# A kernel's tail: all four residuals on GpSimd, step 6 stored by ScalarE

**Profile.** One profiled execution on the slowest core, in us unless ns is written; L12 is line 12 of the kernel. 1 busy time (PEld: TensorE's weight loads), 2 busy tenths in 40 slices (PEclk: granted clock), 3 DMA queues, 4 the chain that ended last, 5 costly groups with the idle time before them and its releaser, 6 DMA issues.

```text
span 220.7 us, 2782 instructions; the slowest of 8 cores (219.1 to 220.7 us)
## 1 busy us (share of the span) xinstructions
PE 212.5 (96%) x957; PEld 172.3 (78%) x957; DVE 143.9 (65%) x298; ACT 94.5 (43%) x152; POOL 35.5 (16%) x58
## 2 busy tenths in 40 slices
PE   7999999999999999999999999999999999999980
PEld 5557888888889889888887888888888888788870
DVE  3635679999985684745792499526970588135983
ACT  3567768780674303453413533156212641236141
POOL 4100000314000040000040005100420023001283
PEclk9999999999999999999999999999999999999998
DMA  5899999813400033421325123350244012300023
GB/s 117 237 358 335 291 339 349 307 53 102 118 21 0 3 93 98 131 83 27 113 76 157 38 78 115 116 122 0 82 122 133 0 49 52 137 6 0 0 105 133
DMA packets 20536, 25.89 MB, mean 117 GB/s; under 512 B 2085, under 2 KB 11557, under 8 KB 20266
## 3 DMA queue, kind: packets, MB, share of 16 engines
q1 hardware_dynamic: 20370, 25.58, 37.4%
q10 hardware_dynamic: 152, 0.14, 0.2%
HBM read 18.89 MB, written 6.82 MB: 116 GB/s over the span
## 4 chain that ended last, share of the span: by engine, by line
PE 92%; POOL 2%; DVE 1%; issue 1%; ACT 1%; POOLq 1%; DVEq 0%
PE psum L503 81%; PE psum L628 2%; PE psum L586 2%; PE psum L584 2%; PE psum L585 2%; POOL y_late L1349 1%; PE psum L639 1%; PE psum L472 1%; POOL y_rstd L1320 1%; POOLq L106 1%; PE psum L640 1%; PE psum L480 0%; DVE left_lo L1009 0%; DVE w_lo_c L1018 0%; ACT x_late_hi L858 0%
## 5 line engine op out<-in xcount | busy, mean ns | idle before, releaser
L1320 POOL TENSOR_TENSOR h_rstd<-h_ve,minus_half 128x1 f32<-128x1 f32 x8 | 5.3, 662 | 94.8 <-DVE h_ve L966 94.8
L1320 POOL TENSOR_TENSOR x_rstd<-x_ve,minus_half 128x1 f32<-128x1 f32 x16 | 13.6, 848 | 32.5 <-DVE x_ve L966 32.5
L1009 DVE TENSOR_TENSOR left_lo<-xn,left_hi 128x512 fp32r<-128x512 f32 x5 | 3.5, 692 | 21.6 <-ACT left_hi L753 21.6
L790 ACT COPY psum<-bias_all 128x512 f32<-128x512 f32 x28 | 16.5, 591 | 0.8
L503 PE MATMUL psum<-w_hi,left_hi 128*128 128x512 f32 x60 | 16.7, 395 | 0.0
L503 PE MATMUL psum<-w_hi,left_lo 128*128 128x512 f32 x60 | 16.5, 391 | 0.0
L761 ACT CAST left_hi<-gate_c 128x512 fp32r<-128x512 f32 x6 | 3.7, 621 | 29.3 <-DMA gate_c<-blocks_h 29.3
L503 PE MATMUL psum<-w_lo,left_hi 128*128 128x512 f32 x60 | 16.2, 392 | 0.0
L778 ACT ACTIVATE gate_c<-psum 128x512 f32<-128x512 f32 x8 | 4.8, 599 | 24.4 <-PE psum L503 24.4
L503 PE MATMUL psum<-u_hi,left_hi 128*128 128x512 f32 x56 | 15.1, 392 | 0.0
L503 PE MATMUL psum<-u_lo,left_hi 128*128 128x512 f32 x56 | 15.1, 392 | 0.0
(11 more groups left out here) (172 smaller groups left out, 507.5 us busy)
## 6 DMA issues: line engine op xcount, KB each, us to landing
w_lo_raw<-w SPq DMA_DIRECT2D x4, 512.0 KB, 11.6
u_lo_raw<-u SPq DMA_DIRECT2D x4, 512.0 KB, 14.2
stage<-spectrum SPq DMA_DIRECT2D x2, 1024.0 KB, 17.1
blocks_x<-xn SPq DMA_DIRECT2D x7, 256.0 KB, 2.2
x<-blocks_x SPq DMA_DIRECT2D x28, 64.0 KB, 2.4
blocks_h<-gate_io SPq DMA_DIRECT2D x6, 256.0 KB, 2.1
gate_c<-blocks_h SPq DMA_DIRECT2D x24, 64.0 KB, 2.2
blocks_x<-gate_f SPq DMA_DIRECT2D x5, 256.0 KB, 2.1
```

Of the source, the lines that this page charges most:

```text
L790: act.copy(psum[:, bank_of(t, g), :], bias_all[:, g, :]).then_inc(seeded[bank_of(t, g)], 1)
L1009: dve.tensor_sub(*lo_views(left_lo[side], left_hi[side], "x", t)).then_inc(x_lo_ready, 1)
L1320: pool.tensor_tensor(r[:, t, :], ve[:, t, :], minus_half[:], ALU.pow).then_inc(ready, 1)
```

**Old kernel.**

| | us |
|---|---|
| time, median of 3 runs | 222.1 (221.99 to 222.14) |
| the profiled execution: its own time | 222.41 |
| the profiled execution: span of the slowest core (core 1) | 220.7 |
| spans of the 8 cores | 219.1 to 220.7 |
| TensorE busy | 212.5 (96% of the span) |
| VectorE busy | 143.9 (65%) |
| ScalarE busy | 94.5 (43%) |
| GpSimd busy | 35.5 (16%) |

**Task.**

```python
x = x + layernorm(lstm(layernorm(x), w, u, bias))       # x: 8 steps x 1024 x 512, f32
x = x + layernorm(ffn(layernorm(x)))                    # the ffn over the last axis, 512 wide

def lstm(...):                                          # for each of 8 steps
    g = x_t @ w + bias + h @ u                          # 512 -> 4 gates of 512
    ig, fg, og = sigmoid(g[:, :3*H]); cand = tanh(g[:, 3*H:])
    c = fg * c + ig * cand
    h = og * tanh(c)

def ffn(x, w_real, w_imag, bias):
    y = einsum(fft(x), w_real + 1j * w_imag)
    return real(ifft(y)) + bias
```

**Patch.** The residual of step 4 goes from VectorE to GpSimd, ahead of the root of step 6. Scale and offset of step 6 go from GpSimd to VectorE, between the statistics of the two halves of step 7. On VectorE the low part of step 7's operand (`x2_lo_part(T - 1)`) moves behind the offsets of step 4 and the variance of step 5. On ScalarE `x1_unshift` moves behind the normalization of step 5. The store of step 6 goes from SyncE to ScalarE, behind the store of the first half of step 7. One semaphore `out_ready` takes the place of two.

```diff
--- before.py
+++ after.py
@@ -319,14 +319,13 @@
         y_done = sem("y_done")
         y_seeded = sem("y_seeded")
         y_offset_ready = sem("y_offset_ready")
-        y_mean_scaled = sem("y_mean_scaled")
         y_normed = sem("y_normed")
         minus_shift_ready = sem("minus_shift_ready")
         x1_unshifted = sem("x1_unshifted")
         y_summed = sem("y_summed")
         y_aggregated = sem("y_aggregated")
         y_last_centered = sem("y_last_centered")
-        out_ready = {engine: sem(f"out_ready_{engine}") for engine in ("dve", "pool")}
+        out_ready = sem("out_ready")
         out_last_ready = sem("out_last_ready")
 
         block = ctx.enter_context(nc.Block())
@@ -361,10 +360,6 @@
 
         def flat(tile):
             return tile[:].rearrange("p k n -> p (k n)")
-
-        def out_engine(t):
-
-            return "dve" if t == T - 4 else "pool"
 
         @block.sync
         def _(sp):
@@ -404,8 +399,7 @@
                 sp.dma_start(stage[r][:], spectrum[r]).then_inc(spectrum_loaded[r], 16)
 
             def store(t):
-                engine = out_engine(t)
-                sp.wait_ge(out_ready[engine], len([s for s in range(t + 1) if out_engine(s) == engine]))
+                sp.wait_ge(out_ready, t + 1)
                 sp.dma_start(out[t], y_at[t]).then_inc(out_stored[t], 16)
 
             load_x(0)
@@ -457,7 +451,7 @@
                 read_blocks("x2", t)
                 if t - 4 < EARLY_Y:
                     store(t - 4)
-            for t in range(T - LATE, T - 1):
+            for t in range(T - LATE, T - 2):
                 store(t)
             sp.wait_ge(out_last_ready, 2)
             sp.dma_start(out[T - 1][:, HALVES[1]], y_at[T - 1][:, HALVES[1]]).then_inc(out_stored[T - 1], 16)
@@ -947,13 +941,14 @@
             for n in range(len(HALVES)):
                 seed_y(T - 1, n)
             x2_hi_part(T - 1)
-            y_norm(T - 5)
-            y_norm(T - 4)
+            for t in range(T - LATE, T - 2):
+                y_norm(t)
             x1_unshift()
-            y_norm(T - 3)
             y_norm(T - 2)
             act.wait_ge(out_last_ready, 1)
             act.dma_start(out[T - 1][:, HALVES[0]], y_at[T - 1][:, HALVES[0]]).then_inc(out_stored[T - 1], 16)
+            act.wait_ge(out_ready, T - 1)
+            act.dma_start(out[T - 2], y_at[T - 2]).then_inc(out_stored[T - 2], 16)
 
         @block.vector
         def _(dve):
@@ -1108,10 +1103,6 @@
                 dve.tensor_scalar(y_offset[:, t, 0:1], mv[:, t, 0:1], r[:, t, :], h_shift[:, t, :], ALU.mult, ALU.add
                                   ).then_inc(y_offset_ready, 1)
                 dve.tensor_scalar_mul(y_offset[:, t, 1:2], r[:, t, :], -1.0).then_inc(y_offset_ready, 1)
-
-            def take_from_residual(t):
-                dve.wait_ge(y_normed, t + 1)
-                dve.tensor_sub(y_at[t], x_at[t], y_at[t]).then_inc(out_ready["dve"], 1)
 
 
             def y_last_bn_part(n):
@@ -1299,16 +1290,16 @@
             y_aggregate(T - 4)
             y_add_eps(T - 4)
             y_bn(T - 3)
-            x2_lo_part(T - 1)
             y_offsets(T - 4)
             y_aggregate(T - 3)
             y_add_eps(T - 3)
+            x2_lo_part(T - 1)
             y_offsets(T - 3)
-            take_from_residual(T - 4)
             y_bn(T - 2)
             y_aggregate(T - 2)
             y_add_eps(T - 2)
             y_last_bn_part(0)
+            y_offsets(T - 2)
             y_last_bn_part(1)
             y_last_norm()
 
@@ -1334,19 +1325,9 @@
             def rstd_y(t):
                 rstd(y_st, t, y_stat, y_rstd_ready, steps=1)
 
-            def y_offsets(t):
-
-                _, mv, _, r = y_st
-                pool.wait_ge(y_rstd_ready, t + 1)
-                pool.tensor_tensor(y_offset[:, t, 0:1], mv[:, t, 0:1], r[:, t, :], ALU.mult).then_inc(y_mean_scaled, 1)
-                pool.tensor_scalar(y_offset[:, t, 1:2], r[:, t, :], -1.0, None, ALU.mult).then_inc(y_offset_ready, 1)
-                pool.wait_ge(y_mean_scaled, 1)
-                pool.tensor_tensor(y_offset[:, t, 0:1], y_offset[:, t, 0:1], h_shift[:, t, :], ALU.add
-                                   ).then_inc(y_offset_ready, 1)
-
             def take_from_residual(t):
                 pool.wait_ge(y_normed, t + 1)
-                pool.tensor_tensor(y_at[t], x_at[t], y_at[t], ALU.subtract).then_inc(out_ready["pool"], 1)
+                pool.tensor_tensor(y_at[t], x_at[t], y_at[t], ALU.subtract).then_inc(out_ready, 1)
 
             pool.memset(minus_half[:], -0.5).then_inc(minus_half_ready, 1)
             pool.memset(ident[:], 0.0).then_inc(ident_zeroed, 1)
@@ -1375,9 +1356,9 @@
             for t in range(T - 5, T - 2):
                 rstd_y(t)
             take_from_residual(T - 5)
+            take_from_residual(T - 4)
+            rstd_y(T - 2)
             take_from_residual(T - 3)
-            rstd_y(T - 2)
-            y_offsets(T - 2)
             rstd_y(T - 1)
             take_from_residual(T - 2)
```

**Outcome.** The kernel needs nearly the same time, 0.22% less.

The change makes the kernel a little faster: 221.55 us (median of 22 runs, 221.12 to 222.15) against 222.09 (median of 22 runs, 221.49 to 223.1). The ratio is 0.9978, with a 95% interval of 0.997 to 0.9986: 0.49 us by the ratio (0.0022 x 222.09), 0.31 to 0.67 by its interval. The forecast was 221.5. Some executions of these kernels fall in a slower state of the chip, at a lower granted clock and some 13% longer; ratios are taken over fast executions alone, and so need not be the quotient of the medians.

A forecast was written before the change was run, and what follows sets the result against it. The prediction took TensorE to set the pace up to its last product, then a chain of small VectorE and GpSimd steps and stores. A last issue 0.6 us earlier gave 222.1 - 0.6 = 221.5 us, range 221.2 to 222.0.

The forecast's parts named there:

- the half would be issued at about 217.0: Step 7's second-half store, out from behind step 6's store on SyncE: issued at about 217.0 instead of 217.84.
- end the chain at 217.23: GpSimd's residual of step 6 runs from 215.93 to about 217.2; the last issue moves from 217.84 to 217.23, 0.6 us.
- GpSimd's longer list fits ahead of the root of step 7: On GpSimd, three residuals of 1.30 us and a root of 0.57 end at 215.07, before step 7's root at 215.32.
- VectorE gets the time for the offsets of step 6: VectorE, losing its residual of step 4, has time for step 6's offsets before TensorE's last product; no separate size given.
- nearly all of the 0.6 us on the last issue would stay: Landing of the last stores takes 1.8 to 2.4 us, so the time becomes 222.1 - 0.6 = 221.5 us.
- The path to a slower kernel: GpSimd's residuals two and three take 1.69 us, first no earlier: step 7's root 1.1 us later, time about 222.5 us.

**Why the prediction was right, and which of its steps was off.**

The main cause of the gain is that the last stores reach the DMA engines earlier, so that their transfers run on without a gap. Before, the second half of step 7 was finished 2.61 us behind TensorE's last product but stood in SyncE's queue behind the store of step 6, which waited for GpSimd; it was issued at 3.50. The DMA engines were done with the first half of step 7 at about 3.65 and stood idle for 0.22 to 0.31 us, until the data of step 6's store, issued at 3.12, began to move. From the first packet to the last, the last three stores (512 KB) took 2.09 us with that gap and 1.64 without it, and the time from the last product to the end of the span (the tail) fell from 6.16 to 5.71 us.

Either half of the change closes the gap by itself. With only the store of step 6 moved behind step 7's second half, to ScalarE, the tail was 5.76, which is 0.39 of the 0.45 us. With only the work of GpSimd and VectorE moved and the store left where it was, it was 5.88, which is 0.28 of them. The place of the store is the larger part by the tail, but the timed runs (ratios 0.9986 and 0.9985, with intervals that overlap) do not separate the two. That they overlap, and so do not add up, the prediction did not say.

- That the store of step 6 held up step 7's second half, and that the half would be issued at about 217.0 of the old timeline (2.66 behind the last product): right. It is issued at 2.63.
- That step 6's residual would then start right behind the root of step 7, since its tile is ready earlier, and end the chain at 217.23 (2.89 behind the last product): right in mechanism, 0.09 too late. The last issue comes at 2.80, so it moved by 0.70 us, not 0.6.
- That GpSimd's longer list fits ahead of the root of step 7: right. It has 0.49 us to spare where 0.25 was forecast (215.07 against 215.32), and its residuals take 1.27 to 1.30 us.
- That VectorE gets the time for the offsets of step 6 by losing the residual of step 4: the loss was not needed. With that residual put back on VectorE the last issue stays at 2.80, the tail is 5.66 and the kernel takes 221.51 us. The residual slows VectorE (1.52 us) and makes the root of step 6 0.43 us later, but the statistics of step 7's second half still start 0.04 behind the last product.
- That nearly all of the 0.6 us on the last issue would stay, because a store lands 1.8 to 2.4 us behind its issue: this is the step that was off. Of 0.70 us, 0.45 reached the end of the span. Issued within 0.56 us of one another, the three last stores go through the DMA engines without a gap, and the last to be issued lands 2.38 us behind its issue (mean of the cores) instead of 2.18. Another 0.05 goes to one more wait of SyncE behind that landing. With 128 KB taken out of those stores and every issue left in place, the same store landed in 2.1 to 2.2 and the tail fell to 5.44.
- Once the stores meet, the tail goes mainly by the first of them and by the bytes. A last issue that was earlier by 0.33 us (2.80 instead of 3.13, the store moved with and without the work) ended the transfers only 0.10 earlier. With the store and the offsets of step 6 moved and all else as before, the first issue came 0.57 later than with the store moved alone (2.81 instead of 2.24) and the last only 0.23 later; the tail was 0.53 longer.
- The two mis-sizings, 0.70 instead of 0.6 on the issue and 0.25 lost behind it, pull in opposite directions and leave 0.45 of the 0.6 forecast; the measured time moved by 0.31 to 0.67 us. That 221.5 was hit within 0.05 us owes something to that and to the spread of the runs.
- The path to a slower kernel that the prediction named, residuals of 1.69 us, did not come: 1.69 was seen only where VectorE subtracts two tiles of SBUF beside GpSimd. A nearby path is real, though. With the store of step 6 on ScalarE and its offsets on VectorE, but the rest of the order as before, VectorE waits for the root of step 6, step 7 shifts by 0.57 us, and the kernel is slower (ratio 1.0021, 1.0005 to 1.0037).

What the moved work brings is the earlier residual (start at 1.50 instead of 1.83), worth 0.28 us of tail with the store left on SyncE. Once the store is moved it brings 0.10 at the end of the transfers and 0.05 in the tail, since the transfers then bound the end. It is not separately tested which of the reordered steps (the later low part on VectorE, the root of step 6 ahead of step 5's residual) gives it; only that the residual of step 4 is not needed, and that the offsets without the others do harm.

**What to carry to other kernels.**

At the end of a kernel, order stores by when their data is ready, and let none that still waits for an engine stand ahead of one that is ready. With the other moves in place, that order in a single queue gave nearly as much here as a second queue (tail 5.76 against 5.71 us). Look at the transfers, not only at the issues: two changes that each close the same gap do not add up. Then add up the bytes of the last stores: once they move without a gap, only an earlier first store or fewer late bytes shorten the end, and an earlier last issue gives little (0.33 us of it ended the transfers 0.10 earlier). For a gain of 0.2%, measure in the trace from a fixed event (here TensorE's last product) on all cores, since the issue times repeat there within 0.04 us where whole runs spread by 1 us; averaging the spans of all cores over the timed runs is a second witness.

**What the runs showed of the hardware.**

- VectorE and GpSimd hold each other up when both subtract tiles of SBUF. VectorE's subtraction of two SBUF tiles (128x512) took 1.52 us beside GpSimd's residual, where a product of two SBUF tiles in the LSTM steps took 0.68 on average; it ended 0.54 us behind the end of GpSimd's residual (212.65 and 212.11 with the residual of step 4 put back), though it began 0.31 behind its start. GpSimd's next residual, where it followed at once, took 1.68 to 1.70 instead of 1.27 to 1.30. The Trainium skill's page "SBUF — State Buffer", section "Who interferes with whom", says that a VectorE instruction with two SBUF inputs and a GpSimd instruction that reads SBUF exclude each other, the later one blocking. These traces agree: VectorE took 0.84 us more than its 0.68 behind the first residual, and GpSimd some 0.4 more than its 1.27 to 1.30 behind VectorE.
- A store of 64 KB landed in 1.6 to 1.7 us (less data in the last stores). One of 128 KB took 1.8 to 1.9 (the first half of step 7 in the kernel before), one of 256 KB 2.0 to 2.1 (step 5 in the kernel before), and step 6's 256 KB 2.0 to 2.2 with the store moved alone. The Trainium skill's page "DMA: Bandwidth & Descriptors" gives in "Anatomy of one DMA — SWDGE (gpsimd) path" a fixed cost of about 2.0 us plus the bytes at 436 GB/s, a fit for the other way of issuing. By that fit 64, 128 and 256 KB would take 2.2, 2.3 and 2.6 us (an estimate from that page's figures); the stores named here, issued by SyncE and ScalarE, lie below it.
- The first packet of the last three stores moves 0.85 us behind the first issue (3.09 against 2.24, and 3.66 against 2.81 where step 6's offsets were moved without the work around them). The last packet ends within 0.05 us on all cores of a kernel, but the landing is signalled 0.35 to 0.66 us behind it, differently from core to core (kernels before and after). That is most of what tells the tails of the cores apart.
- An issue holds SyncE for 0.33 us and ScalarE for 0.34 to 0.38, and SyncE for 0.43 to 0.46 where it follows at once on another.
